# Ternary weights by two comparisons, another order of work around them, and the value half of the up weights issued from ScalarE's queue

## The chip, the cores and the metric

The kernel runs on the 8 cores of one Trainium2 chip. The batch has 16 sequences of 128 tokens; each core computes two of them (b = 0 and b = 1) from its own copy of all weights, and no core talks to another. The metric is the device time in microseconds (us) of the slowest core. Engines are named as the profile names them: PE is TensorE (PEld its weight loads), DVE is VectorE, ACT is ScalarE, POOL is GpSimd, SP is SyncE, which here only issues DMAs. ACT issues a few DMAs too, from a queue of its own.

## The reference, cut to what matters

Four blocks follow each other. Only the first two are touched by the change, apart from one small step of every layer norm.

```
# block 0: gated MLP with quantised activations and ternary down weights
scale = cond @ norm_w.T + 1.0
h = x * (scale * rsqrt(mean(x*x) + 1e-6))
u = h @ up_w.T;  val, gate = split(u, 2)
h = val * gelu(gate)
s  = 127 / max(|h|) per token;      hq = clip(round(h * s), -128, 127) / s
sw = 1 / max(mean(|down_w|), 1e-5); wq = clip(round(down_w * sw), -1, 1) / sw
x = hq @ wq.T + x
# block 1: attention and MLP, both modulated by a condition vector
t = silu(cond @ W_t1.T + b_t1) @ W_t2.T + b_t2
cond6 = silu(t + c_embd) @ W_c.T + b_c         # g1, b1, g2, b2, a1, a2
h = layernorm(x) * g1 + b1; q, k, v = h @ W_qkv.T + b_qkv
x = x + (softmax(q k^T / sqrt(8)) v @ W_o.T + b_o) * a1     # 16 heads of 8
x = x + (gelu((layernorm(x)*g2 + b2) @ W_f1.T + b_f1) @ W_f2.T + b_f2) * a2
# block 2: layernorm with weight, bias, tanh(cond @ lin_w.T + lin_b)
# block 3: x + relu(x @ Wd_b + bd) @ Wu_b + bu, weights made per sequence from 4 MB of wdd, wdu
```

## The kernel before, in words

Everything is resident in SBUF, and each engine runs one program written out by hand. An engine takes its instructions in the order in which the source lists them; semaphores alone tie the engines together. So the order of calls inside each engine's program is the schedule, and an instruction that waits holds up all that stands behind it on its engine.

**Loads.** SP issues, in this order, `small`, the gate half of the up weights (`gateT`, 256 KB), the value half (`valT`, 256 KB), `downT` (256 KB), `wb` (W_t2, W_c and W_qkv, 640 KB), two halves each of `wdd` and `wdu`, then `wc` and `wa`. ACT issues `x`, `cpk` (biases and condition, 9 KB in 128 pieces of 72 bytes) and `rows`.

**Block 0.** PE multiplies the turned tokens with the gate half (`up(0, 1)`, lines 351 to 358) and the value half (`up(0, 0)`); ACT makes the gelu (`gelu`), DVE the product (`hidden`), its largest value (`largest`), the step (`step`) and the rounded fp16 form (`quantise`). PE turns it (`turned_hidden`), ACT copies it out of PSUM (`hqT`), PE multiplies with the ternary weights `down16` (`ternary_down`), and DVE adds x (`first_residual`). The ternary weights come from: ACT's sum of absolute values (line 654), a PE product with ones that spreads the total (`dtot`, line 369), DVE's mean and its reciprocal, an ACT pass that scales and adds a rounding constant (line 666), and two DVE passes that clip (line 848) and subtract the constant (line 851). Sequence 1 takes the same steps later.

**Condition vector.** `vec2` (line 379) multiplies with W_t2; DVE, ACT and POOL make the silu; four products (line 555) give g1, b1, g2, b2 (`cvec`); `gates(b)` gives a1 and a2 of a sequence; `spread` (line 373) spreads bias rows over the partitions, and ACT copies them (`rowb`).

**Norms.** DVE takes statistics (`stats`, `moments`), adds epsilon (`ve`, line 863), POOL takes the power -0.5 (`root`), DVE normalises (`normed`), PE turns the tile (`turned_norm`). There are six such norms: three per sequence.

**Attention and on.** `projections_bias` and `projections` make q, k, v; ACT and DVE split q and k into bf16 parts (`first_parts`, `split_rest`, `second_split`, `third_split`, ACT's `duplicate`), which PE turns (`turned_stacks`, line 450). The products that make block 3's weights (`adapter`, line 415) are laid between the attention's PE steps. `busy` (line 332) are matmuls whose result nobody reads; they keep PE occupied.

## Time and profile before

| | before |
|---|---|
| median of 3 runs | 54.96 us (54.53 to 55.21) |
| profiled execution | 54.3 us |
| its span, slowest core (core 3) | 52.1 us |
| spans of the 8 cores | 51.7 to 52.1 us |
| granted PE clock, mean of a core | 0.988 to 1.000 |
| busy: PE, DVE, ACT, POOL | 82%, 60%, 49%, 40% of the span |
| chain that ended last, by engine | PE 43%, DVE 21%, DMA 10%, issue 9%, ACT 7% |

The span runs from the first to the last instruction of a core; 2.2 us of the profiled execution lie around it. Times in the rows below are counted from the start of the span of core 3. "PE L354" is the instruction of line 354 on PE; a row such as "10.78 1.02 PE L373" starts at 10.78 us and is busy for 1.02 us. Matmuls in float32 run as two instructions. Since matmuls are pipelined, the distance from one row's start to the next one's tells what a step costs PE when it has nothing to wait for.

### The profile page before, as it was taken

Reading aid. Unit: us, or ns where it says so; the run is one execution under the profiler, and the core shown is the slowest. Engines: PE = TensorE matmul, PEld = TensorE weight load, DVE = VectorE, ACT = ScalarE, POOL = GpSimd, SP = SyncE. Lnnn points to the kernel's source line nnn. Section 1 sums busy time; section 2 is a strip of 40 time slices with the busy share of each in tenths; the row PEclk is TensorE's granted clock in tenths of the full one; section 3 lists DMA queues with packets and bytes.
Section 4 is the critical chain, followed back from the end, with each engine's and each line's share of the span. In section 5 each row is a group of like instructions: output and inputs, shape, how many; then the busy total and the mean of one; then the engine's idle time right before and its main releaser. Section 6 shows DMA issues by size and latency. Waiting matters only on the chain.

```text
span 52.1 us, 1252 instructions; the slowest of 8 cores (51.7 to 52.1 us)
## 1 busy us (share of the span) xinstructions
PE 42.6 (82%) x475; PEld 27.8 (53%) x475; DVE 31.2 (60%) x89; ACT 25.5 (49%) x58; POOL 21.0 (40%) x47
## 2 busy tenths in 40 slices
PE   4998849998899976998956895499998999996900
PEld 2333226543958643655616395276784979752800
DVE  2996505847996068077999879786297434541220
ACT  0194057566953368057630769009963656353200
POOL 4956880203040020400399999984040591240000
PEclk9999999999999999999999999999999999999998
DMA  0797979998999999994120001100000000000011
GB/s 0 166 183 212 232 235 363 318 315 296 321 333 384 308 333 350 320 303 173 41 72 0 0 13 50 50 0 13 0 0 0 0 0 0 0 13 0 0 50 50
DMA packets 2648, 7.16 MB, mean 137 GB/s; under 512 B 433, under 2 KB 1361, under 8 KB 2130
## 3 DMA queue, kind: packets, MB, share of 16 engines
q1 hardware_dynamic: 2352, 6.93, 43.8%
q10 hardware_dynamic: 290, 0.14, 1.2%
q8 instruction: 4, 0.07, 0.5%
q14 instruction: 2, 0.02, 0.2%
HBM read 6.68 MB, written 0.13 MB: 131 GB/s over the span
## 4 chain that ended last, share of the span: by engine, by line
PE 43%; DVE 21%; DMA 10%; issue 9%; ACT 7%; SPq 2%; POOLq 1%; POOL 1%; DVEq 0%; ACTq 0%
DMA wup<-valT_dram 10%; PE banks L354 6%; PE banks L502 5%; PE banks L415 5%; DVE nmax L909 5%; PE banks L422 3%; PE banks L435 2%; PE banks L519 2%; DVE mparts L919 2%; ACT probs L721 2%; PE banks L450 2%; DVE stack L898 2%; PE banks L530 2%; PE banks L373 2%; PE banks L510 2%
## 5 line engine op out<-in xcount | busy, mean ns | idle before, releaser
L266 POOL TENSOR_TENSOR rstd<-ve,neghalf 128x1 f32<-128x1 f32 x6 | 3.3, 553 | 10.8 <-DVE ve L863 10.8
L909 DVE TENSOR_REDUCE nmax<-banks 128x8 f32<-128x1024 f32 (+1 forms) x5 | 4.9, 1005 | 1.0 <-PE banks L470 1.0
L721 ACT ACTIVATE probs<-banks 128x1024 f32<-128x1024 f32 x4 | 3.9, 1021 | 2.9 <-PE banks L489 2.9
L354 PE MATMUL banks<-wup,hT 128*128 128x512 f32 x8 | 4.4, 634 | 1.1 <-DMA wup<-valT_dram 0.7
L332 PE MATMUL banks<-sel,identb 128*128 128x512 bf16 x13 | 3.9, 379 | 0.0
L716 ACT COPY qkT<-banks 128x1024 bf16<-128x1024 bf16 x2 | 2.0, 1012 | 3.6 <-PE banks L450 3.6
L276 POOL COPY stack<-stack 128x128 f32<-128x128 f32 x2 | 0.6, 290 | 7.6 <-ACT stack L699 7.6
L337 PE MATMUL banks<-const-bfloat16-1.0 128*128 128x512 bf16 x6 | 2.7, 623 | 0.8 <-PEq L1069 0.8
L502 PE MATMUL banks<-probs,ones_pad 128*32 128x128 f32 x64 | 2.6, 278 | 0.6 <-ACT probs L721 0.5
L450 PE MATMUL banks<-identb,stack 128*128 128x128 bf16 x32 | 2.1, 219 | 1.1 <-DVE stack L898 1.1
L727 ACT ACTIVATE g2T<-banks,cpk 128x128 f32<-128x128 f32 x8 | 2.3, 368 | 1.2 <-PE banks L519 1.2
L450 PEld LDWEIGHTS banks<-identb,stack 128*128 128x128 bf16 x32 | 1.8, 98 | 2.0 <-issue 2.0
L857 DVE BATCH_NORM_STATS2 st<-banks 128x6 f32<-128x128 f32 x4 | 1.2, 299 | 2.7 <-PE banks L514 1.4
L808 DVE SCALAR_TENSOR_TENSOR hid<-banks,rinv,gate 128x512 f32<-128x512 f32 x2 | 1.5, 746 | 2.2 <-PE banks L354 2.2
L868 DVE TENSOR_SCALAR xn<-banks,mv,rstd 128x128 f32<-128x128 f32 x4 | 1.5, 386 | 2.0 <-POOL rstd L266 2.0
L643 ACT ACTIVATE gate<-banks,rinv 128x512 f32<-128x512 f32 x2 | 1.4, 687 | 2.6 <-PE banks L354 2.6
L415 PE MATMUL banks<-wdd,hl 128*32 128x256 f32 x32 | 2.1, 384 | 0.5 <-issue 0.5
L305 POOL TENSOR_TENSOR wf_s<-wc,a_row 128x512 f32<-128x512 f32 x2 | 2.5, 1272 | 0.0
L634 ACT ACT_TABLE_LOAD x1 | 1.3, 1283 | 2.4 <-DVE rows L776 2.4
L354 PEld LDWEIGHTS banks<-wup,hT 128*128 128x128 f32 x8 | 1.2, 189 | 2.3 <-issue 1.5
L519 PE MATMUL banks<-h2T,wc 128*128 128x128 f32 x16 | 2.2, 281 | 0.2 <-ACT h2T L680 0.2
L502 PE MATMUL banks<-probs,v_pad 128*32 128x128 f32 x64 | 2.3, 274 | 0.0
(152 smaller groups left out, 115.9 us busy)
## 6 DMA issues: line engine op xcount, KB each, us to landing
wdd<-wdd_dram SPq DMA_DIRECT2D x2, 1024.0 KB, 11.8
wdu<-wdu_dram SPq DMA_DIRECT2D x2, 1024.0 KB, 17.0
wb<-wb_dram SPq DMA_DIRECT2D x1, 640.0 KB, 7.4
wc<-wc_dram SPq DMA_DIRECT2D x1, 576.0 KB, 18.9
wup<-gateT_dram SPq DMA_DIRECT2D x1, 256.0 KB, 4.1
wup<-valT_dram SPq DMA_DIRECT2D x1, 256.0 KB, 5.4
wdown<-downT_dram SPq DMA_DIRECT2D x1, 256.0 KB, 5.9
wa<-wa_dram SPq DMA_DIRECT2D x1, 256.0 KB, 19.9
```

Of the source, the lines that this page charges most:

```text
L266: pool.tensor_tensor(rstd[:, n, b:b + 1], ve[:, n, b:b + 1], neghalf[:, 0:1], ALU.pow).then_inc(s[f"rstd{k}_ready"], 1)
L305: pool.tensor_tensor(wf2_s[:, b, :, :], wc[:, W_F2:W_F2 + FF].rearrange("p (c d) -> p c d", d=D), a_row[:, b, 1, :].unsqueeze(1).broadcast ...
L332: pe.matmul(bank(b, i, NC * P), identb[:, :], sel[:, :, :].rearrange("p c k -> p (c k)"), start=True, stop=True)
L337: pe.matmul(bank(0, BD, NC * P), one[:, 0:P], one, start=True, stop=True)
L354: pe.matmul(bank(b, j, FF), hT[:, b, :], wup[:, j * FF:(j + 1) * FF], start=True, stop=True).then_inc(s["u_done"], 1)
L415: mm = pe.matmul(cb[j * STRIP:(j + 1) * STRIP, n * S * D:(n + 1) * S * D], hl[:, o:o + STRIP], w[:, i, j, :], start=(i == 0), stop=(i == G ...
L450: mm = pe.transpose(t[:, (w * NC + c) * P:(w * NC + c + 1) * P], stack[:, b, w, hf, JU * c:JU * (c + 1), :].rearrange("p h r -> p (h r)"), ...
L502: mm = pe.matmul(pb[b][c * STRIP:(c + 1) * STRIP, (BA, BB)[den], 0:P], w, probs[:, b, hf, j, c * P:(c + 1) * P], start=(slot == 0), stop=( ...
L519: pe.matmul(hidden_bank(b, c), wc[:, W_F1 + c * D:W_F1 + (c + 1) * D], h2T[:, b, :], start=True, stop=True).then_inc(s["f1_done"], 1)
L721: act.activation(probs[:, b, hf, :, :], pb[b][:, JU * hf:JU * (hf + 1), :], ACT.Exp, scale=SM_SCALE).then_inc(s["probs_ready"], 1)
L727: act.activation(g2T[:, b, c, :], hidden_bank(b, c), ACT.Gelu_apprx_tanh, bias=vec(V_BF1 + c)).then_inc(s["g2_ready"], 1)
L909: dve.tensor_reduce(nmax[:, b, lo:hi], pb[b][:, lo:hi, :].rearrange("p j (c k) -> p j c k", k=P), AX_X, ALU.max, negate=True).then_inc(s[" ...
```

## The change

1. **Loads.** `valT` is issued from ACT's queue, second there, behind `x` and ahead of `cpk` and `rows`. SP's queue is `small`, `gateT`, `downT`, `wt2` (W_t2 alone, 64 KB), `wb` (now 576 KB), and the rest as it was.
2. **Ternary weights.** After the mean, DVE writes `w > mean/2` (float32 in, fp16 out), and a second pass writes `(w < -mean/2) - (w > mean/2)`: the negated ternary weight. The output step is negated too. ACT's scaling pass, the reciprocal, the clip and the subtraction are gone.
3. **Order.** `up(1, 0)` and `spread` move behind the first ternary product; both `gates` and `spread` move ahead of sequence 1's `turned_hidden`; DVE does `hidden(1)` after sequence 0's norm; the four small `hl` instructions move from DVE's start to behind sequence 0's statistics. `rowb` is copied by ACT after sequence 1's `hqT`. POOL makes both gate rows first, sequence 1's before sequence 0's, then both `x1b`.
4. **Epsilon.** It is put into the statistics: `st` is 9 wide, its last three numbers preset by two small memsets, and `bn_aggr` gives variance plus epsilon. The six `ve` instructions are gone.

```diff
-            sp.dma_start(wup[:, 0:FF], t_in["valT"]).then_inc(s["ld_val"], 16)
             sp.dma_start(wdown[:, :], t_in["downT"]).then_inc(s["ld_down"], 16)
+            sp.dma_start(wt2[:, :], t_in["wt2"]).then_inc(s["ld_wt2"], 16)
...
             act.dma_start(x[:, :, :], t_in["x"]).then_inc(s["ld_x"], 16)
+            act.dma_start(wup[:, 0:FF], t_in["valT"]).then_inc(s["ld_val"], 16)
             act.dma_start(cpk[:, :], t_in["cpk"]).then_inc(s["ld_cpk"], 16)
...
-            act.wait_ge(s["wround_ready"], 1)
-            act.activation(down_q[:, :], wdown[:, :], ACT.Copy, bias=ROUND32, scale=wmean[:, 2:3]
-                           ).then_inc(s["wround_ready"], 1)
+            turned_hidden(0)
...
-            dve.tensor_scalar(down_c[:, :], down_q[:, :], ROUND32 + 1.0, ROUND32 - 1.0, ALU.min, ALU.max
-                              ).then_inc(s["wround_ready"], 1)
-            dve.tensor_scalar(down16[:, :, :].rearrange("p c d -> p (c d)"), down_c[:, :], -ROUND32, None, ALU.add
-                              ).then_inc(s["down16_ready"], 1)
+            for n, (f, op) in ((WM_HALF, (0.5, ALU.max)), (WM_NEGHALF, (-0.5, ALU.min)), (WM_NEG, (-1.0, ALU.min))):
+                dve.tensor_scalar(wmean[:, n:n + 1], total, f / (D * FF), f * 1e-5, ALU.mult, op
+                                  ).then_inc(s["wmean_ready"], 1)
+            dve.wait_ge(s["wmean_ready"], 2)
+            dve.tensor_scalar(down_up[:, :], wdown[:, :], wmean[:, WM_HALF:WM_HALF + 1], None, ALU.is_gt
+                              ).then_inc(s["dup16_ready"], 1)
+            dve.wait_ge(s["dup16_ready"], 1)
+            dve.scalar_tensor_tensor(out=down16[:, :, :].rearrange("p c d -> p (c d)"), in0=wdown[:, :],
+                                     scalar=wmean[:, WM_NEGHALF:WM_NEGHALF + 1], in1=down_up[:, :],
+                                     op0=ALU.is_lt, op1=ALU.subtract).then_inc(s["down16_ready"], 1)
...
                 dve.bn_aggr(mv[:, n, b, :], st[:, n, b, :]).then_inc(s[f"mv{n + 1}_ready"], 1)
-                dve.wait_ge(s[f"mv{n + 1}_ready"], b + 1)
-                dve.tensor_scalar(ve[:, n, b:b + 1], mv[:, n, b, 1:2], 1e-5, None, ALU.add
-                                  ).then_inc(s[f"ve{n + 1}_ready"], 1)
...
+                pe.matmul(bank(1, (BD, BC)[b], 2 * D), z2[:, 3, b:b + 1].broadcast_to([P, P]), wb[:, W_C + 4 * D:W_C + 6 * D],
+                          start=True, stop=True).then_inc(s["arow_done"], 1)
...
+            up(1, 0)
+
+            pe.wait_ge(s["ld_wb"], 16)
             pe.wait_ge(s["s2_ready"], 1)
```

PE, from the product with ones to the first ternary product. Before (L354 is `up`, L373 `spread`, L379 `vec2`, L332 `busy`, L387 `turned_hidden(0)`, L394 `ternary_down(0)`):

```order
L369 MATMUL banks<-wmean,ones 128x1 [waits tanb_ready,dsum_ready]
L354 MATMUL banks<-wup,hT 128x512 [waits ld_val,hT_ready]
L373 MATMUL banks<-rows,ident 128x512 [waits ld_rows]
L379 MATMUL banks<-z,wb 128x2 [waits wmean_ready,s1_ready,ld_wb]
L332 MATMUL banks<-sel,identb 128x512
L387 MATMUL banks<-ident,hq 128x128 [waits hq_ready]
L387 MATMUL banks<-ident,hq 128x128 x3
L332 MATMUL banks<-sel,identb 128x512 x2
L394 MATMUL banks<-down,hqT 128x128 [waits hqT_ready,down16_ready]
```

The same place now (L361 is `up`, L547 `vec2`, L339 `busy`, L383 `turned_hidden(0)`, L390 `ternary_down(0)`):

```order
L375 MATMUL banks<-wmean,ones 128x1 [waits dsum_ready]
L339 MATMUL banks<-sel,identb 128x512 x2
L383 MATMUL banks<-ident,hq 128x128 [waits hq_ready]
L383 MATMUL banks<-ident,hq 128x128 x3
L339 MATMUL banks<-sel,identb 128x512
L547 MATMUL banks<-z,wt 128x2 [waits tanb_ready,s1_ready,ld_wt2]
L339 MATMUL banks<-sel,identb 128x512 x2
L390 MATMUL banks<-down,hqT 128x128 [waits hqT_ready,down16_ready]
L390 MATMUL banks<-down,hqT 128x128 x3
L361 MATMUL banks<-wup,hT 128x512 [waits ld_val,hT_ready]
L555 MATMUL banks<-z,wb 128x2 [waits s2_ready,ld_wb]
```

The last `up` moved from ahead of the first ternary product to behind it, and the `spread` left this place.

PE, from sequence 0's projections (L435, L437) to the second ternary product (L394) and the last gates (L404), before:

```order
L435 MATMUL banks<-wb,h1T 128x256 [waits h1T_ready]
L437 MATMUL banks<-wb,h1T 128x128
L387 MATMUL banks<-ident,hq 128x128 [waits hq_ready]
L387 MATMUL banks<-ident,hq 128x128 x3
L404 MATMUL banks<-wb,z 128x256 [waits cvec_ready]
L394 MATMUL banks<-down,hqT 128x128 [waits hqT_ready,down16_ready]
L394 MATMUL banks<-down,hqT 128x128 x3
L404 MATMUL banks<-wb,z 128x256 [waits araw_ready]
L415 MATMUL banks<-wdd,hl 32x256 [waits ld_wdd1,araw_ready,hl_ready]
```

The same place now (L428, L430 are the projections, L397 both gates, L565 `spread`, L383 `turned_hidden(1)`, L421 and L423 sequence 1's bias rows, L390 the second ternary product, L408 the first `adapter` product):

```order
L428 MATMUL banks<-wb,h1T 128x256 [waits h1T_ready]
L430 MATMUL banks<-wb,h1T 128x128
L397 MATMUL banks<-wb,z 128x256 [waits cvec_ready] x2
L565 MATMUL banks<-rows,ident 128x512
L383 MATMUL banks<-ident,hq 128x128 [waits hq_ready,araw_ready]
L383 MATMUL banks<-ident,hq 128x128 x3
L421 MATMUL banks<-rows,ident 128x256 [waits ld_rows,hid_ready]
L423 MATMUL banks<-rows,ident 128x128
L390 MATMUL banks<-down,hqT 128x128 [waits hqT_ready,down16_ready]
L390 MATMUL banks<-down,hqT 128x128 x3
L408 MATMUL banks<-wdd,hl 32x256 [waits ld_wdd1,araw_ready,hl_ready]
```

Gates, `spread` and sequence 1's bias rows now stand between the projections and the second ternary product.

DVE, from the largest value of sequence 0 to sequence 1's product, before (L820 `step`, L836 and L840 the mean and its reciprocal, L829 the fp16 form, L844 the vector after `vec2`):

```order
L814 TENSOR_REDUCE amax<-hid 128x1 [waits hid_ready]
L836 TENSOR_SCALAR wmean<-banks 128x1 [waits dtot_done]
L820 TENSOR_SCALAR s<-amax 128x1 [waits amax_ready]
L840 RECIPROCAL wmean<-wmean 128x1 [waits wmean_ready]
L825 RECIPROCAL qs<-s 128x1 [waits s127_ready]
L826 TENSOR_SCALAR osc<-s,wmean 128x1
L829 TENSOR_SCALAR hq<-hid,qs 128x512 [waits qs_ready]
L844 SCALAR_TENSOR_TENSOR z<-banks,cpk 128x2 [waits vec2_done]
L848 TENSOR_SCALAR down_c<-down_q 128x512 [waits wround_ready]
L851 TENSOR_SCALAR down<-down_c 128x512 [waits wround_ready]
L808 SCALAR_TENSOR_TENSOR hid<-banks,rinv,gate 128x512 [waits u_done,gate_ready]
```

And now (L818, L823, L825 are step, reciprocal and fp16 form, L843 the three means, L846 and L849 the two comparisons, L876 the first residual):

```order
L812 TENSOR_REDUCE amax<-hid 128x1 [waits hid_ready]
L818 TENSOR_SCALAR s<-amax 128x1 [waits amax_ready]
L823 RECIPROCAL qs<-s 128x1 [waits s127_ready]
L825 TENSOR_SCALAR hq<-hid,qs 128x512 [waits qs_ready]
L843 TENSOR_SCALAR wmean<-banks 128x1 [waits dtot_done]
L843 TENSOR_SCALAR wmean<-banks 128x1 x2
L846 TENSOR_SCALAR down_up<-wdown,wmean 128x512 [waits wmean_ready]
L849 SCALAR_TENSOR_TENSOR down<-wdown,wmean,down_up 128x512 [waits dup16_ready]
L832 TENSOR_SCALAR osc<-s,wmean 128x1 [waits wmean_ready,s127_ready]
L855 SCALAR_TENSOR_TENSOR z<-banks,cpk 128x2 [waits vec2_done]
L876 SCALAR_TENSOR_TENSOR x<-banks,osc,x 128x128 [waits osc_ready,y_done]
```

The fp16 form now comes straight after its step, the weights follow it without leaving DVE, and sequence 1's product is no longer ahead of the first residual.

## Rows read from the trace of the kernel before

**Rows 1.** Chain of waits in order of time: start us, us, what.
```profile
1.62 5.42 DMA wup<-valT_dram
7.18 1.10 PE banks L354 x2
...
20.19 1.50 PE banks L415 x24
21.69 1.00 PE banks L450 x16
```
**Rows 2.** Timeline, SP's and ACT's queues at the start: start us, us, engine line.
```profile
1.17 0.41 SPq L208 DMA_DIRECT2D wup<-gateT_dram  x1
1.62 0.42 SPq L209 DMA_DIRECT2D wup<-valT_dram  x1
1.17 0.44 ACTq L629 DMA_DIRECT2D cpk<-cpk_dram  x1
```
**Rows 3.** The page's DMA issues: size, us from issue to landing.
```profile
wup<-gateT_dram SPq DMA_DIRECT2D x1, 256.0 KB, 4.1
wup<-valT_dram SPq DMA_DIRECT2D x1, 256.0 KB, 5.4
wdown<-downT_dram SPq DMA_DIRECT2D x1, 256.0 KB, 5.9
```
**Rows 4.** Busy time by stretch, last three columns: PE clock, DMA share, GB/s.
```profile
3.90:4.20 0.30, 0.30 (x3) 0.28 (x4) 0.27 (x2) 0.30 (x4) 0.00 (x0) 1.00 0.11 21
4.50:5.00 0.50, 0.50 (x3) 0.03 (x1) 0.49 (x2) 0.01 (x1) 0.42 (x2) 1.00 1.16 328
```
**Rows 5.** Timeline, PE, `up(0, 1)` of core 3, then of core 2 with `up(0, 0)`.
```profile
5.38 1.10 PE L354 MATMUL banks<-wup,hT 128*128 128x512 f32 x2 [0.35 <-DMA wup<-gateT_dram]
5.68 2.39 PE L354 MATMUL banks<-wup,hT 128*128 128x512 f32 x4
```
**Rows 6.** Timeline, DVE, from the largest value to sequence 1's product.
```profile
9.18 0.69 DVE L814 TENSOR_REDUCE amax<-hid 128x1 f32<-128x512 f32 x1
10.47 0.49 DVE L829 TENSOR_SCALAR hq<-hid,qs 128x512 f16<-128x512 f32 x1
12.55 0.43 DVE L851 TENSOR_SCALAR down<-down_c 128x512 f16<-128x512 f32 x1
12.89 0.74 DVE L808 SCALAR_TENSOR_TENSOR hid<-banks,rinv,gate 128x512 f32<-128x512 f32 x1
```
**Rows 7.** Timeline, PE with two ACT rows, from the last `up` to the second gates.
```profile
9.84 1.10 PE L354 MATMUL banks<-wup,hT 128*128 128x512 f32 x2
10.78 1.02 PE L373 MATMUL banks<-rows,ident 128*128 128x512 f32 x2
...
13.16 0.38 PE L394 MATMUL banks<-down,hqT 128*128 128x128 f16 x4 [0.35 <-ACT hqT L648]
13.38 1.01 PE L555 MATMUL banks<-z,wb 128*128 128x2 f32 x8
...
15.90 0.60 PE L428 MATMUL banks<-rows,ident 128*128 128x256 f32 x2
16.61 0.70 PE L435 MATMUL banks<-wb,h1T 128*128 128x256 f32 x2
17.37 0.39 PE L387 MATMUL banks<-ident,hq 128*128 128x128 f16 x4
17.79 0.60 ACT L648 ACTIVATE hqT<-banks 128x512 f16<-128x512 f16 x1 [1.23 <-PE banks L387]
18.98 0.70 PE L404 MATMUL banks<-wb,z 128*128 128x256 f32 x2
19.98 0.41 ACT L687 COPY stack<-stack 128x256 bf16<-128x256 bf16 x1
```
**Rows 8.** Timeline, sequence 1's third norm, DVE and POOL.
```profile
45.83 0.15 DVE L863 TENSOR_SCALAR ve<-mv 128x1 f32<-128x1 f32 x1
46.06 0.55 POOL L266 TENSOR_TENSOR rstd<-ve,neghalf 128x1 f32<-128x1 f32 x1 [1.46 <-DVE ve L863]
```

More of the change, by code:

```diff
@@ L50 @@
 ROUND16 = 1536.0
-ROUND32 = 12582912.0
+WM_SUM, WM_NEG, WM_HALF, WM_NEGHALF = range(4)
 SM_SCALE = float(DH) ** -0.5
@@ L94, in build_program @@
         wdown = sb("wdown", [P, FF])
-        down_q = sb("down_q", [P, FF])
-        down_c = sb("down_c", [P, FF])
+        down_abs = sb("down_abs", [P, FF])
+        down_up = sb("down_up", [P, FF], F16)
         down16 = sb("down16", [P, NF, D], F16)
-        wmean = sb("wmean", [P, 3])
+        wmean = sb("wmean", [P, 4])
+        wt2 = sb("wt2", [P, D])
         wb = sb("wb", [P, NWB])
@@ L653, in _ @@
             act.wait_ge(s["ld_down"], 16)
[L654 removed]
+            act.activation(down_abs[:, :], wdown[:, :], ACT.Abs, accum_out=wmean[:, WM_SUM:WM_SUM + 1]
+                           ).then_inc(s["dsum_ready"], 1)
             act.wait_ge(s["ld_cpk"], 16)
@@ L740, in gates @@
             def gates(b):
-                act.wait_ge(s["arow_done"], b + 1)
-                act.copy(a_raw[:, b, :], cb[:, 0:2 * D]).then_inc(s["araw_ready"], 1)
+                act.wait_ge(s["arow_done"], S - b)
+                act.copy(a_raw[:, b, :], bank(1, (BD, BC)[b], 2 * D)).then_inc(s["araw_ready"], 1)
             normed(0, G1, BC, "xn1T_done", h1T, "h1T_ready")
-            turned_hidden(1)
             first_parts(0)
+            gates(1)
             gates(0)
             placed_values(0)
-            gates(1)
+            turned_hidden(1)
+            act.wait_ge(s["spread_done"], 1)
+            act.copy(rowb[:, :], bank(0, BD, 4 * D)).then_inc(s["rowb_ready"], 1)
             duplicate(0)
@@ L777, in _ @@
             dve.memset(ones[:, :], 1.0).then_inc(s["ones_ready"], 1)
+            dve.memset(st[:, :, :, 6:8], 0.0).then_inc(s["eps_ready"], 1)
+            dve.memset(st[:, :, :, 8:9], 1e-5 * D).then_inc(s["eps_ready"], 1)
             dve.wait_ge(s["hl_zero"], 1)
@@ L796, in _ @@
                                   ).then_inc(s["hT_ready"], 1)
-            dve.wait_ge(s["ld_cpk"], 16)
-            for q in range(GD):
-                r = slice(CD * q, CD * (q + 1))
-                h = dve.tensor_scalar(hl[r, WIN + S * q:WIN + S * (q + 1)], cpk[r, V_COND:V_COND + S], 0.1, None,
-                                      ALU.mult)
-                if q >= GD - 2:
-                    h.then_inc(s["hl_ready"], 1)
             def hidden(b):
@@ L964, in _ @@
             moments(0, 0)
+            dve.wait_ge(s["ld_cpk"], 16)
+            for q in range(GD):
+                r = slice(CD * q, CD * (q + 1))
+                h = dve.tensor_scalar(hl[r, WIN + S * q:WIN + S * (q + 1)], cpk[r, V_COND:V_COND + S], 0.1, None,
+                                      ALU.mult)
+                if q >= GD - 2:
+                    h.then_inc(s["hl_ready"], 1)
             dve.wait_ge(s["cvec_done"], 1)
```

120 lines of the change are left out of this document (58 added, 62 removed).

## The prediction, as it was made before the changed kernel had run

> **What bounds the kernel now.** I read the chain of waits first. Its first large piece is no computation: the value half of the up weights, issued at 1.62, ends 5.42 us later at 7.04, and `up(0, 0)` starts at 7.18 [rows 1]. From there to 11.93 us the chain stays on PE, and the timeline shows PE without a gap. Then the chain passes through DVE's two passes that make the ternary weights, and PE again, until `turned_stacks(0)`, the first piece of the attention, at 21.69, behind 1.50 us of `adapter` products that start at 20.19 [rows 1]. Behind this point the change alters nothing but the `ve` instructions (and POOL's order of rows that are wanted late). So the question has three parts: when does `up(0, 0)` start, how long is it from there to the first `adapter` product, and what do the `ve` instructions cost. The granted clock is 0.99 to 1.00 throughout, and PE is never idle long enough in my new schedule (0.5 us at most before the first ternary product, 0.35 us now) for me to expect another.
>
> **The load.** The gate half lands at 1.17 + 4.1 = 5.3 and the value half at 1.62 + 5.4 = 7.0 [rows 2, 3]. The gate half lets `up(0, 1)` start at 5.38 on core 3 and 5.68 on core 2 [rows 5]. PE could start `up(0, 0)` some 0.94 us behind it (the distance of two such products is 10.78 - 9.84 [rows 7]): at 6.3. The wait for the value half therefore costs up to 7.18 - 6.3 = 0.85 us on core 3. On core 2 both products run as one piece of 2.39 us [rows 5], and there next to nothing is to be had; the slowest core decides, and it moves from run to run.
> Is there room to land it earlier? Both halves are 512 KB together, and behind `small` and `x` the 16 DMA engines are mostly full. But between 3.90 and 4.20 us they are busy for 0.11 of the time and move 21 GB/s, against 328 GB/s between 4.50 and 5.00 [rows 4], although the value half was issued at 1.62. This hole lies where the gate half's pieces end and the next load of the same queue begins. Issued from ACT's queue at 1.17, in the place of `cpk` [rows 2], the value half is on offer beside the gate half. What fills the hole comes for nothing; what goes beside the gate half takes engine time from it. The bounds: nothing gained (the hole stays, and 512 KB take as long as ever), and 0.85 us (both there when PE wants them). Filling a hole of some 0.3 to 0.6 us lands the value half by that much earlier, and holds the gate half back by a few tenths. I take **0.45 us**, near the middle.
> The Trainium skill ("DMA: Bandwidth & Descriptors", section "Issuing engines are not separate DMA queues") says that DMAs started from several engines interleave on the same 16 DMA engines, and that only the sequencer's time to start them is saved. By that rule this part brings 0.45 us at most, one place in a queue, and the gate half pays for what the value half gets. The trace agrees that engines are shared, but its hole is time that sharing doesn't explain.
> `downT` moves up to SP's third place (from 2.09 to 1.62); it lands at 8.0 now [rows 3], and ACT's sum is wanted by PE at 9.7 - 0.45. `cpk` goes behind 256 KB: it is first used by ACT near 8.9 and may land 2 us later. ACT's first activations start 0.45 us later for one more issue, with over 1 us of slack before the gelu at 6.58. `wt2`, 64 KB, is ahead of `wb`, which lands at 10 and is wanted at 13. All these count nothing; a late `wt2` or sum would cost its own lateness.
>
> **The ternary weights, with the load as before.** Now: largest value ends 9.87, the fp16 form starts at 10.47 with the mean's three instructions laid between, and the weights wait for ACT's pass, `vec2` and DVE, and end at 12.98 [rows 6]; PE starts the product at 13.16 [rows 7]. New: step and reciprocal (0.14 and 0.15, with 0.05 us gaps) put the fp16 form at 10.25 to 10.74; three mean instructions start 0.07 apart; the first comparison starts at 10.97. It is not in the trace. Its bounds are the one-source passes of 512 numbers, 0.43 and 0.49 [rows 6]: I take 0.46, to 11.43. The second has two tensors: bounds 0.43 and 0.74 (`hid`, two tensors, one of them in PSUM [rows 6]); I take the near one, 0.72, to 12.2. `vec2` is done before (PE 11.3), and the `z` instruction that stood before the weights comes behind them. The product starts at **12.3 instead of 13.16**.
> "VectorE: DVE Perf Modes" of the Trainium skill (section "What auto-detection actually checks") gives its double rate in float32 to one-source passes only; at 0.96 GHz and one number per cycle 512 numbers take 0.53 us beside a fixed part. The pass of 0.43 agrees that one source goes faster.
>
> **PE behind it.** Steps by distances of starts: ternary product 0.22 and four condition products 0.86, from 13.16 and 13.38 [rows 7] and the bias rows that follow them at 14.24; bias rows 0.71, projections 0.76 [rows 7]; a turned norm 0.17, one `busy` 0.22; a `spread` 0.86 and a pair of gates 0.44 (half of its columns); four turned fp16 tiles 0.22.
> New schedule: product 12.30, `up(1, 0)` 12.52, condition products 13.46 (the silu ends near 13.3, since `z` starts at 12.25 and its way took 1.07), last result 14.47. DVE: `cvec` 14.55, norm 14.63 to 14.97 (variance at 13.56, root to 14.2; the four `hl`, 0.75 us, lie in this wait). PE: turned norm 15.02, bias rows 15.19, `busy` 15.9, projections 16.12 (16.61 now [rows 7]). Then two gates 16.88, `spread` 17.76, turned tiles 18.62, bias rows 18.84, and the second ternary product when ACT has copied the turned tiles: 19.0 + 0.05 + 0.60 = 19.65 (that copy took 0.60 [rows 7]), so 19.75. `adapter` starts at 19.97 instead of 20.19. **Gain 0.22 us.** Most of the 0.86 is spent again: `up(1, 0)` and `spread`, 1.8 us, were moved into this stretch, not removed. Against them stand the 1.5 us that PE loses now between the turned tiles (17.37) and `adapter` (20.19), where its own steps need 1.3 of 2.8 us; they will hold work.
> The cover: sequence 1's residual comes 1.2 us later than now, then `third_split(0)` ends near 21.0, and ACT, with `rowb` (0.57) now in between, ends its `duplicate(0)` at 21.05 (L687 starts at 19.98 now [rows 7], then 20.2). `turned_stacks(0)` wants both at 21.47. So 0.4 us of cover is left; what goes beyond it is paid in full.
>
> **Epsilon.** Six `ve` of 0.15 us, each 0.22 us from the end of the variance to POOL's start. Where is it on the path? In the first norm `cvec` ends later; in the second norms PE is held by other products; in sequence 1's third norm DVE, POOL, DVE, PE, ACT follow each other with nothing else [rows 8], and 0.2 us is saved. `bn_aggr` over nine numbers instead of six: bounds nothing and its half again, 0.09; I take nothing. The two memsets at DVE's start lie beside POOL's memset. **Gain 0.20 us.**
>
> **Sum.** 54.3 - 0.45 - 0.22 - 0.20 = 53.4 us for a profiled execution. The median of the runs lies 0.66 above the profiled one: 54.05 us, 0.9 us (1.6%) less than 54.96.
>
> **Rivals.**
> *A, the load pays in full.* The hole is filled, the gate half is not held back, `up(0, 0)` follows `up(0, 1)`, and the second comparison is nearer to 0.43. For it: the 0.11 share in the hole [rows 4], core 2 [rows 5]. Against: 512 KB at 328 GB/s take 1.6 us, with little room. Gain 0.8 + 0.4 + 0.2 = 1.4: 53.55 us. Chance 0.27.
> *B, the transfer is no earlier.* The hole has another cause and stays, or the two halves share what there was: `up(0, 0)` at 7.1. Gain 0.1 + 0.22 + 0.2: 54.45 us. This is what the skill's rule would give. Chance 0.22.
> *C, slower: the gate half comes as late as the value half.* They share engines piece by piece, both land at 7.0, and `up(0, 0)` must wait for `up(0, 1)`, which now begins only then: 7.1 + 0.94 = 8.05, 0.87 later than now. Less the 0.42 of the rest: 0.45 slower, 55.4 us. It decides once the gate half lands after 6.55, since 6.55 + 0.1 + 0.94 = 7.18 + 0.42. Against it: the gate half has a head start while `x` fills ACT's queue. Chance 0.12.
> *D, the cover breaks.* `third_split(0)` or `duplicate(0)` end after 21.9, so that `turned_stacks(0)` starts later than its 21.47 by 0.4 and more; a comparison of 0.74 in place of 0.46 would add 0.3. Gain of the load and epsilon alone, less 0.2: 54.5 us. Chance 0.07.
>
> **How the numbers follow.** The forecast has 0.32. About 2%, 1.1 us, can be told from no change here. Faster by more: A with 0.25 and the forecast's better end with 0.08, 0.33. Slower by more takes C with both halves after 7.6 us: 0.05. Within 2%: 0.62. The range runs from A with its run-to-run difference (53.3) to short of C (55.1); the forecast's own is 53.7 to 54.4.
>
> **What would show it.** Right: `up(0, 0)` starts at 6.5 to 6.9, the first ternary product at 11.7 to 12.0, the first `adapter` product at 19.4 to 19.6, `turned_stacks(0)` straight behind it without a wait, and 0.2 us less between the variance and the third norm. B shows as 7.0 for `up(0, 0)`; C as `up(0, 1)` after 6.5; D as a wait before `turned_stacks(0)`. Wrong altogether: a lower granted clock, or a new wait behind 24 us, where I expect none.

## The result, and the profile after

| | before | after |
|---|---|---|
| median of the executions compared | 54.64 us of 20 (54.17 to 57.77) | 57.78 us of 20 (54.96 to 58.25) |
| ratio, after to before | | 1.017 (95%: 1.013 to 1.021) |
| profiled execution | 54.3 us | 55.16 us |
| spans of its 8 cores | 51.7 to 52.1 us | 51.0 51.7 53.0 51.9 52.6 51.1 52.1 51.8 us |
| busy: PE, DVE, ACT, POOL | 82%, 60%, 49%, 40% | 84%, 59%, 47%, 40% |
| chain, by engine | PE 43%, DVE 21%, DMA 10%, issue 9%, ACT 7% | PE 48%, DVE 22%, DMA 9%, issue 7%, ACT 5% |

The change made the kernel slower: 57.78 us where 54.05 was predicted. The ratio leaves out the executions that are over 1.5% above the fastest, here 14 of the changed kernel's 20, and so understates it. In 12 of the 20 executions of the changed kernel one core at least (three at most) has a span of 55.0 to 56.0 us, and these are cores 1, 2, 3, 4, 5 and 7, now this one and now that, while the best core of the same execution has 50.0 to 51.1. All but one of those 16 long cores have a recorded mean PE clock of 1.000. So the change has two faces: the best cores of its profiled execution (51.0) are shorter than any core of before's (51.7), and the slowest decides. The profiled execution, 55.16, is one of the shortest; no trace of one with a core over 55 was kept, and what happens there is read below from the traces of experiments 2 and 5.

The chain of waits of core 2, the slowest of the profiled execution, in order of time (start us, us, what):

```profile
1.18 4.98 DMA wup<-gateT_dram
6.29 3.56 PE banks L361 x4
...
13.02 0.76 DVE down L849
13.83 0.40 PE banks L390 x4
...
21.47 1.43 PE banks L408 x24
22.90 1.00 PE banks L443 x16
```

In [rows 1] the value half headed the chain and `up(0, 0)` started at 7.18. Now it is the gate half, and both `up(0, *)` products (L361, L354 of before) follow it as one piece of 3.56 us. The page's DMA issues, size and us from issue to landing, against [rows 3]:

```profile
wup<-gateT_dram SPq DMA_DIRECT2D x1, 256.0 KB, 5.0
wup<-valT_dram ACTq DMA_DIRECT2D x1, 256.0 KB, 5.7
wdown<-downT_dram SPq DMA_DIRECT2D x1, 256.0 KB, 6.8
```

The gate half was 4.1 us on its way and is 5.0 now; on the 8 cores it lands 4.5 to 6.1 us after its issue, where it took 3.1 to 4.3. The value half, issued at the same moment (1.18), lands 4.7 to 6.3 us after it, nearly together with the gate half. PE's timeline tells what that does (start us, us, instruction, idle time before it). Core 0, one of the two best (L339 are fillers, the `busy` matmuls whose result nobody reads):

```profile
4.25 0.81 PE L339 MATMUL banks<-sel,identb 128*128 128x512 bf16 x3
5.85 1.95 PE L361 MATMUL banks<-wup,hT 128*128 128x512 f32 x4 [0.79 <-DMA wup<-gateT_dram]
...
11.80 0.40 PE L390 MATMUL banks<-down,hqT 128*128 128x128 f16 x4 [0.26 <-DVE down L849]
...
15.52 0.59 PE L428 MATMUL banks<-wb,h1T 128*128 128x256 f32 x2
...
16.17 1.03 PE L397 MATMUL banks<-wb,z 128*128 128x256 f32 x4
...
19.37 1.50 PE L408 MATMUL banks<-wdd,hl 128*32 128x256 f32 x24
20.80 1.07 PE L443 MATMUL banks<-identb,stack 128*128 128x128 bf16 x16
```

Core 4, with the latest gate half:

```profile
4.41 1.49 PE L339 MATMUL banks<-sel,identb 128*128 128x512 bf16 x3
7.40 1.95 PE L361 MATMUL banks<-wup,hT 128*128 128x512 f32 x4 [1.50 <-DMA wup<-gateT_dram]
```

And core 2:

```profile
4.41 1.49 PE L339 MATMUL banks<-sel,identb 128*128 128x512 bf16 x3
6.29 3.55 PE L361 MATMUL banks<-wup,hT 128*128 128x512 f32 x4 [0.40 <-DMA wup<-gateT_dram]
```

Two separate losses are to be seen. Core 4 is **late**: it waits 1.50 us for the gate half. Core 2 has the gate half at 6.16, but its two up products (four matmul instructions) take 3.55 us instead of 1.95, near **half rate**. Experiment 5 below ties such durations to the lower level of TensorE's clock, 1.2 GHz in the place of 2.4. Of the eight cores only core 2 shows it on the up products in this execution; its three fillers before them are slow too (1.49 us, 0.81 on core 0), but so are those of core 4, whose products run at full rate. Core 2's clock column reads 1.00 over all of it: the duration is what gives it away.

Where the rest of the time goes can be read from three distances, which the first loads don't disturb. The first two start at the four small products that directly follow both up products (L369 now, L362 before); the third ends where SP issues the output.

| | before | after | predicted |
|---|---|---|---|
| small products to first ternary product | 4.95 | 4.06 | 0.86 less |
| small products to first `adapter` product | 11.98 | 11.64 | 0.22 less |
| `turned_stacks(0)` to the output's issue | 27.88 | 27.77 | 0.20 less |

Each agrees on the eight cores to 0.03 us. What follows the issue, 2.4 to 2.6 us, is the output's transfer. No edit touches it, and it varies by itself: it takes up to 2.6 us in the profile of before, and 2.4 to 2.5 in those of the changed kernel and of experiments 2 and 8, whose last part is that of before. The expectations below count to the end of the span (30.5 before, 30.2 now) and so take some of it in.

The computing path has become 0.34 + 0.11 = 0.45 us shorter. Cores 0 and 5 (51.0 and 51.1 us) gained at the load too: their up products are done at 7.73 and 7.77, against 7.82 to 8.21 before. What the other cores lose, they lose before the second up product ends.

### The profile page after: what moved, and what is told of

Its sections match the earlier page's. It is cut to its first block, busy times and chain, and to the rows that moved or that the text cites. A ratio compares the mean times of both kernels' runs of the same rounds, so it can differ in the third digit from the quotient of the medians.

```text
span 53.0 us, 1261 instructions; the slowest of 8 cores (51.0 to 53.0 us)
## 1 busy us (share of the span) xinstructions
PE 44.7 (84%) x477; PEld 28.7 (54%) x477; DVE 31.4 (59%) x86; ACT 24.9 (47%) x57; POOL 21.0 (40%) x47
## 4 chain that ended last, share of the span: by engine, by line
PE 48%; DVE 22%; DMA 9%; issue 7%; ACT 5%; POOLq 1%; POOL 1%; SPq 1%; DVEq 0%; ACTq 0%
DMA wup<-gateT_dram 9%; PE banks L361 8%; PE banks L495 5%; PE banks L408 5%; DVE nmax L911 5%; PE banks L415 3%; DVE mparts L921 2%; PE banks L512 2%; PE banks L428 2%; ACT probs L721 2%; PE banks L443 2%; DVE stack L900 2%; PE banks L421 2%; PE banks L523 2%; PE banks L397 2%
## 5 line engine op out<-in xcount | busy, mean ns | idle before, releaser
L267 POOL TENSOR_TENSOR rstd<-mv,neghalf 128x1 f32<-128x1 f32 x6 | 3.3, 554 | 11.4 <-DVE mv L866 11.4
L361 PE MATMUL banks<-wup,hT 128*128 128x512 f32 x8 | 5.8, 838 | 0.4 <-DMA wup<-gateT_dram 0.4
L339 PE MATMUL banks<-sel,identb 128*128 128x512 bf16 x15 | 5.4, 429 | 0.0
L648 ACT ACTIVATE gate<-banks,rinv 128x512 f32<-128x512 f32 x2 | 1.4, 687 | 4.2 <-PE banks L361 4.2
L361 PEld LDWEIGHTS banks<-wup,hT 128*128 128x128 f32 x8 | 1.8, 258 | 2.3 <-issue 2.3
```

Of the source, the lines that this page charges most:

```text
L267: pool.tensor_tensor(rstd[:, n, b:b + 1], mv[:, n, b, 1:2], neghalf[:, 0:1], ALU.pow).then_inc(s[f"rstd{k}_ready"], 1)
L339: pe.matmul(bank(b, i, NC * P), identb[:, :], sel[:, :, :].rearrange("p c k -> p (c k)"), start=True, stop=True)
L361: pe.matmul(bank(b, j, FF), hT[:, b, :], wup[:, j * FF:(j + 1) * FF], start=True, stop=True).then_inc(s["u_done"], 1)
```

## The experiments

Each kernel ran on a chip beside executions of before on the same chip; ratios are to those, with a 95% interval. Experiments 1 to 4 shared one chip, on which the kernel before had a median of 54.62 us (of 29); beside the changed kernel it had 54.64.

**1. The value half back behind the gate half, all else as changed.**

```diff
 sp.dma_start(wup[:, FF:2 * FF], t_in["gateT"])...
+sp.dma_start(wup[:, 0:FF], t_in["valT"])...
 sp.dma_start(wdown[:, :], t_in["downT"])...
 act.dma_start(x[:, :, :], t_in["x"])...
-act.dma_start(wup[:, 0:FF], t_in["valT"])...
```

> The changed kernel with the value half of the up weights back in SP's queue, third, behind the gate half; cpk is again second in ACT's queue. Everything else as changed. Theory L (the load made it slower: the gate half, delayed by sharing the DMA engines, starts the first product late, and on some cores PE, idle before it, keeps the lower clock into the products): the gate half's product starts at 5.1 to 5.7 us on all cores, the value half's at 6.8 to 7.2, the first adapter product at 19.6 to 19.8, spans 51.0 to 51.5, time 53.5 to 54.0 us (ratio to before 0.985 to 0.99) with few executions at 57 and above. Rival O (the new order or the comparisons made it slower): time stays at 55 to 56 us, and the distance from the value half's product to the first adapter product is over 13.0 us.

Measured: median 54.24 us of 13 executions, ratio 0.996 (0.992 to 1.000), spans 50.5 to 51.7 us. The gate product starts at 4.80 to 5.69 again. The distances of the computing path stay: 11.64 and 27.78. So this one load costs 3.5 us (57.78 to 54.24). Without it the rest of the change takes the median 0.4 us under before's, as its path promises; that is 0.2 us above the range expected, and the ratio, whose interval ends at 1.000, barely shows it.

**2. The value half on ACT's queue in the kernel before, nothing else.** The same two lines the other way.

> The kernel before with one edit: the value half is issued from ACT's queue, second, ahead of cpk. Theory L: the gate half's product starts at 5.8 to 7.4 us as in the changed kernel, the value half's directly behind it, slowest core over 53 us, time 55.5 to 56.5 us in its better executions (ratio 1.02 to 1.03) and many executions at 58 us and above. Rival O: no slower than before, ratio 0.99 to 1.00.

Measured: median 58.88 us of 7, ratio 1.037 (1.026 to 1.047), worst core 56.7 us. PE's timeline of that core 1:

```profile
4.69 1.49 PE L331 MATMUL banks<-sel,identb 128*128 128x512 bf16 x3
6.96 3.75 PE L353 MATMUL banks<-wup,hT 128*128 128x512 f32 x4 [0.78 <-DMA wup<-gateT_dram]
...
11.58 2.08 PE L353 MATMUL banks<-wup,hT 128*128 128x512 f32 x2
...
13.74 1.99 PE L353 MATMUL banks<-wup,hT 128*128 128x512 f32 x2
```

All four up products, eight matmuls, run at about half rate here, up to 15.6 us; a single up product took 1.10 in [rows 7] and takes 2.08 and 1.99 here. The first `adapter` product starts at 24.98 instead of 20.19. And core 6 of the same execution:

```profile
4.22 0.81 PE L331 MATMUL banks<-sel,identb 128*128 128x512 bf16 x3
6.95 3.65 PE L353 MATMUL banks<-wup,hT 128*128 128x512 f32 x4 [1.92 <-DMA wup<-gateT_dram]
```

Its fillers (L331) took 0.81 us, a full rate; then PE stood still for 1.92 us, and what came next was at half rate. The load alone makes both losses, without any of the other edits.

**3. The changed kernel with more fillers while it waits.**

```diff
-busy(3)
+busy(8)
```

> The changed kernel with 8 instead of 3 of the matmuls that nobody reads ahead of the first up product. It parts the two costs of the late gate half. If the lower clock is the larger part (theory C): PE is kept at work until 6.0 (higher clock) or 7.1 (lower clock), no core computes its up products at twice their duration any more, the executions at 57 to 58 us vanish, median 55.0 to 55.3 us although the products start up to 0.3 us later where the gate half was early. If the clock plays no part: the same spread of executions as the changed kernel, all some tenths slower, median about 58 us.

Measured: median 54.66 us of 12, ratio 1.003 (0.999 to 1.008), no core over 54.2 us in any execution. The timeline of core 6:

```profile
4.40 2.48 PE L339 MATMUL banks<-sel,identb 128*128 128x512 bf16 x8
6.79 1.96 PE L361 MATMUL banks<-wup,hT 128*128 128x512 f32 x4
```

No core's pair of up products takes more than 1.96 us. Over all executions, spans of 53 us and more are 47 of 160 in the changed kernel, 2 of 96 here, 3 of 104 in experiment 1, and 10 of 232 in the kernel before that ran beside them. The gate products still start late, at 6.37 to 7.31. This splits the loss: of the 3.5 us between the changed kernel and experiment 1, 3.1 (57.78 to 54.66) are the half rate, and only 0.4 (54.66 to 54.24) the lateness itself. The median is even under the 55.0 to 55.3 expected.

**4. Experiment 1 with two fillers more** (`busy(5)`).

> The kernel of the first run (value half back in SP's queue) with 5 instead of 3 of the matmuls that nobody reads ahead of the first up product. If the clock at the first products is a matter of PE idling between 5.0 and 7.2 us, the cores that now begin at the lower clock gain a few tenths and the rare executions above 56 us vanish: median 53.5 us, ratio 0.98. If it is not: the same as the first run or 0.1 us slower.

Measured: median 54.21 us of 12, ratio 0.991 (0.987 to 0.995). The 53.5 expected missed: the median of experiment 1 is the same, 54.24. Where the gate half comes early, more fillers give little; only the one execution in 13 at 57.51 has no counterpart here (highest 55.69).

**5. The changed kernel with the value half third in ACT's queue, behind `cpk`.**

```diff
 act.dma_start(x[:, :, :], t_in["x"])...
-act.dma_start(wup[:, 0:FF], t_in["valT"])...
 act.dma_start(cpk[:, :], t_in["cpk"])...
+act.dma_start(wup[:, 0:FF], t_in["valT"])...
```

> The changed kernel with ACT's queue in the order x, cpk, value half (the value half third instead of second). Theory S (the two halves share the DMA engines from the moment both are on offer, so the gate half lands late in the measure in which the value half overlaps it): the overlap shrinks by one place of 0.45 us, the gate half's product starts at 5.3 to 6.3 us instead of 5.8 to 7.4, fewer cores with up products of twice their duration, time 54.3 to 55.3 us. Rival Q (a load of this size in ACT's queue delays SP's, wherever it stands): as the changed kernel, slowest gate product at 7.0 to 7.4 us and executions at 58 us.

Measured: median 57.66 us of 5, ratio 1.053 (1.044 to 1.062). Both expectations missed, and usefully. Its page:

```profile
wup<-gateT_dram SPq DMA_DIRECT2D x1, 256.0 KB, 3.4
wdown<-downT_dram SPq DMA_DIRECT2D x1, 256.0 KB, 6.9
wup<-valT_dram ACTq DMA_DIRECT2D x1, 256.0 KB, 7.1
```

Issued 0.47 us later and behind `cpk`, the value half no longer delays the gate half, which lands after 3.4 us (3.3 to 4.0 on the eight cores). It now lands together with `downT`, the load behind the gate half in SP's queue, and its own product is late: 8.29 to 9.24. The granted clock of the slowest core, 5, by stretches of 1 us (third from the right; the column of PE's busy time comes first):

```profile
8.00:9.00 1.00, 0.14 (x1) 0.17 (x2) 0.00 (x0) 0.45 (x1) 0.00 (x0) 1.00 1.12 358
9.00:10.00 1.00, 1.00 (x2) 0.13 (x2) 0.00 (x0) 0.28 (x2) 0.00 (x0) 0.56 1.00 302
10.00:11.00 1.00, 1.00 (x3) 0.41 (x3) 0.22 (x1) 0.00 (x0) 0.00 (x0) 0.50 0.92 308
```

PE's timeline of the same core:

```profile
5.69 1.03 PE L361 MATMUL banks<-wup,hT 128*128 128x512 f32 x2
8.86 1.80 PE L361 MATMUL banks<-wup,hT 128*128 128x512 f32 x2 [2.14 <-DMA wup<-valT_dram]
...
11.53 2.08 PE L361 MATMUL banks<-wup,hT 128*128 128x512 f32 x2
```

Here the clock column does show it: PE waited 2.14 us for the value half, the clock fell to 0.50, the 1.2 GHz level, and an up product took 2.08 us, the duration of experiment 2. That ties the doubled durations to the clock. It is a tie by duration alone where the column reads 1.00.

**6. Experiment 1 with `cpk` behind `rows` in ACT's queue**, to see whether `cpk` makes the hole in the loads.

> The kernel of the first run (value half back in SP's queue) with ACT's queue in the order x, rows, cpk: the 128 pieces of 72 bytes are issued at about 2.4 instead of 1.2 us. If these pieces make the hole between the gate and the value half (DMA busy for 0.1 of 3.9 to 4.2 us in the kernel before): the value half lands 0.3 to 0.6 us earlier, its product starts at 6.5 to 6.9 us, time 53.6 to 53.9. If the hole belongs to the change from one load to the next in a queue: value half's product at 6.8 to 7.4 as in the first run, time 54.0 to 54.3, provided that cpk still lands before 8.8 us.

Measured: median 54.36 us of 4, ratio 0.989 (0.980 to 0.999), but on the six cores that wait for the value half its product starts at 6.95 to 8.39, no earlier. The hole of [rows 4] is still there on core 3, at its old place:

```profile
3.90:4.20 0.30, 0.30 (x3) 0.28 (x4) 0.27 (x2) 0.29 (x2) 0.00 (x0) 1.00 0.00 0
```

Each of the other seven cores has such a stretch too, with a share under 0.2 somewhere between 3.9 and 5.0 us. So `cpk` is not its cause. What is, stays open.

**7. The kernel before with the epsilon edit alone.**

```diff
+dve.memset(st[:, :, :, 6:8], 0.0)
+dve.memset(st[:, :, :, 8:9], 1e-5 * D)
-dve.bn_stats(st[:, n, b, :], src)
+dve.bn_stats(st[:, n, b, 0:6], src)
-dve.tensor_scalar(ve[:, n, b:b + 1], mv[:, n, b, 1:2], 1e-5, None, ALU.add)
-pool.tensor_tensor(rstd..., ve[:, n, b:b + 1], neghalf[:, 0:1], ALU.pow)
+pool.tensor_tensor(rstd..., mv[:, n, b, 1:2], neghalf[:, 0:1], ALU.pow)
```

> The kernel before with one edit: epsilon in the statistics, the six small DVE instructions gone. The prediction's step: nothing before turned_stacks(0), 0.20 us behind it. The changed kernel and the first run show 30.2 us from turned_stacks(0) to the end against 30.5 before. If that is this edit, the distance is 30.2 here too, and the time is 0.2 to 0.3 us (0.4 to 0.5%) under the kernel before: ratio 0.995. If it is POOL's or ACT's new order, the distance stays at 30.4 to 30.5 and the ratio at 1.00.

Measured: median 54.35 us of 6, ratio 0.989 (0.980 to 0.999). The distance from the small products to `adapter` is 11.81, 0.17 less, and from `turned_stacks(0)` to the output's issue 27.62, 0.26 less. Together 0.43 us, where 0.20 was predicted.

**8. The kernel before with the two comparisons alone**, the order on PE left as it was.

```diff
-act.activation(down_q, wdown, ACT.Copy, bias=ROUND32, scale=wmean[:, 2:3])
-dve.tensor_scalar(down_c, down_q, ROUND32 + 1.0, ROUND32 - 1.0, ALU.min, ALU.max)
-dve.tensor_scalar(down16, down_c, -ROUND32, None, ALU.add)
+dve.tensor_scalar(down_up, wdown, wmean[:, 2:3], None, ALU.is_gt)
+dve.scalar_tensor_tensor(out=down16, in0=wdown, scalar=wmean[:, 3:4], in1=down_up,
+                         op0=ALU.is_lt, op1=ALU.subtract)
```

> The kernel before with the ternary weights made by the two comparisons, straight behind the fp16 form on DVE, and ACT's pass, the reciprocal, the clip and the subtraction gone; no instruction is moved on PE. The prediction held that the first ternary product is released by the weights. PE comes to it 0.35 us early in the kernel before, so it can start at most 0.35 us earlier: first vector product to first ternary product 4.6 to 4.7 us instead of 4.95, vector product to first adapter product 11.7 to 11.9 instead of 11.98, time 0.1 to 0.3 us less, ratio 0.995 to 1.00. Rival: DVE runs the comparisons while PE waits for nothing of DVE, ACT's copy of the turned tiles is the last to come, and both distances stay.

Measured: median 54.99 us of 10, ratio 0.998 (0.992 to 1.003). An earlier ternary product was expected, or, by the rival, the same; the distance from the small products to it is 5.13, more than the 4.95 of before. The timeline of core 3, DVE with ACT and PE:

```profile
11.24 0.48 DVE L839 TENSOR_SCALAR down_up<-wdown,wmean 128x512 f16<-128x512 f32 x1
11.75 0.75 DVE L842 SCALAR_TENSOR_TENSOR down<-wdown,wmean,down_up 128x512 f16<-128x512 f32 x1
...
12.42 0.21 DVE L846 SCALAR_TENSOR_TENSOR z<-banks,cpk 128x2 f32<-128x2 f32 x1
...
12.67 0.20 ACT L665 ACTIVATE z<-z 128x2 f32<-128x2 f32 x1 [1.85 <-DVE z L846]
12.78 0.58 ACT L648 ACTIVATE hqT<-banks 128x512 f16<-128x512 f16 x1
...
13.51 0.38 PE L394 MATMUL banks<-down,hqT 128*128 128x128 f16 x4 [0.53 <-ACT hqT L648]
```

The weights are ready at 12.50, but the small `z` instruction now stands behind both comparisons on DVE, ACT's tanh of `z` waits for it, and `hqT`, queued behind the tanh on ACT, is the other input of the product. [Rows 7] already named it: the product of before waited for `<-ACT hqT L648`, not for the weights. The comparisons pay only with the new order, in which ACT copies `hqT` ahead of `z`.

**9. Experiment 4, with POOL's rows as in before** (gate row, bias, gate row, bias).

```diff
-gate_rows(1)
-gate_rows(0)
-residual_bias(0)
-residual_bias(1)
+gate_rows(1)
+residual_bias(1)
+gate_rows(0)
+residual_bias(0)
```

(`x1b` waits for its own bias row, and PE for both `x1b`.)

> The kernel of the fourth run (value half back in SP's queue, 5 filler matmuls) with POOL's row work interleaved again as in the kernel before: each x1b straight behind its own rows. In the changed kernel and the first run DVE's second mparts cast takes 0.96 us instead of 0.72 and ends with POOL's wf product, which ends 11.95 us behind turned_stacks(0) instead of 11.80. If the cast is held by that POOL product, and the product by POOL's pause of 0.14 us ahead of the x1b pair, the cast ends 0.15 us earlier and turned_stacks(0) to the end takes 30.05 us instead of 30.20: time 0.15 us under the fourth run, ratio 0.985 to 0.99. If the cast's length comes from something else, 30.2 stays.

Measured: median 53.88 us of 13, ratio 0.993 (0.989 to 0.998), against before's 54.73 of 25. `turned_stacks(0)` to the output's issue is 27.61 instead of 27.77. Sequence 1's cast of the maxima on DVE and POOL's weight row, core 3, first of experiment 4:

```profile
31.06 2.51 POOL L313 TENSOR_TENSOR wf_s<-wc,a_row 128x512 f32<-128x512 f32 x2
...
32.63 0.98 DVE L921 CAST mparts<-nmax 128x16 bf16<-128x16 f32 x1
```

and of this one:

```profile
30.49 2.50 POOL L313 TENSOR_TENSOR wf_s<-wc,a_row 128x512 f32<-128x512 f32 x2
...
32.29 0.73 DVE L921 CAST mparts<-nmax 128x16 bf16<-128x16 f32 x1
```

The cast ends at 33.61 and 33.02, each 0.03 to 0.04 us behind POOL's rows (33.57 and 32.99): the earlier POOL is done, the shorter the cast. This version is faster than the changed kernel, and by 0.2 to 1.1% faster than before.

**10. The kernel before with epsilon and two fillers more.**

> The kernel before with the epsilon edit and 5 filler matmuls, nothing else: what the changed kernel is worth without its load, its order and its comparisons. By the traces the order and the comparisons are worth 11.85 - 11.64 = 0.21 us, less the 0.15 us given back behind 24 us. So this kernel should lie 0.05 to 0.1 us above the fourth run and 0.2 us above the ninth, ratio 0.988 to 0.993. If the order were worth more than the traces show, the gap to the ninth would be over 0.4 us.

Measured: median 54.37 us of 12, ratio 0.994 (0.990 to 0.997). By the ratios to before on the same chip these two small edits get as much as experiment 9 does (0.993). By the medians they lie 0.49 us above it, more than the 0.2 that the traces explain and more than the 0.4 that would speak for a larger worth of the order. The runs don't settle which is right.

**11. Experiment 1 with `downT` in ACT's queue, second.** Another 256 KB beside the gate half, and nothing of it wanted by the first products.

```diff
 sp.dma_start(wup[:, 0:FF], t_in["valT"])...
-sp.dma_start(wdown[:, :], t_in["downT"])...
 act.dma_start(x[:, :, :], t_in["x"])...
+act.dma_start(wdown[:, :], t_in["downT"])...
```

> The first run's kernel with downT, not the value half, issued second in ACT's queue (SP: small, gate half, value half, wt2, wb). Another load of the same 256 KB beside the gate half. If two loads on offer together share the DMA engines whatever they hold, gate half and downT land together at 5.5 to 7 us, the value half after 7.5, the first product starts at 5.8 to 7 us and the value half's after 7.6: time 56 us and more. If the value half itself was the trouble (its half of the same tile), the gate half lands at 5.3 as before and the time is that of the first run, 54.0 to 54.5.

Measured: median 58.08 us of 5 (56.35 to 58.76). The gate half lands 3.5 to 5.8 us after its issue, `downT` 4.2 to 6.1, and the value half after 5.9 to 6.8, so that its product starts at 7.7 to 8.6. Its page, of core 6:

```profile
wdown<-downT_dram ACTq DMA_DIRECT2D x1, 256.0 KB, 6.0
wup<-gateT_dram SPq DMA_DIRECT2D x1, 256.0 KB, 5.7
wup<-valT_dram SPq DMA_DIRECT2D x1, 256.0 KB, 6.8
```

So another load of 256 KB beside the gate half delays it too, and it isn't the value half itself that did. But the delay is less regular: five cores have the gate half after 5.1 to 5.8 us, and three after 3.5 to 4.0, as in before. The time is also raised by the late value half, so the two can't be parted here.

## Why the prediction failed, step by step

**The load: the step that failed first.** It said that "what fills the hole comes for nothing", and took a gain of 0.45 us between bounds of 0 and 0.85; a loss was left to rival C with 0.12. Measured: the first up product starts at 5.85 to 7.40 us instead of 5.11 to 5.69, and the value product directly behind it, 0.94 later. What decides is when the second of the two starts: 7.0 on average before, and 6.8 to 8.3 after. Cores 0 and 5, at 6.8, got part of the gain that was forecast; the other cores lost, or gained nothing. The bound below should have been a loss: the two loads are issued together and land together, so the *first* of them to be wanted pays for the second, and the product order (gate, then value) had been made for the one-queue order. Experiments 2 and 11 show it on either kernel and with either load, 5 shows the value half pairing with another load once its place in the queue has changed. The hole that the gain was to come from is not filled everywhere: on cores 3 to 6 a stretch with a share under 0.2 is left, on core 3 later than before (cores 0, 1, 2 and 7 show none):

```profile
4.20:4.50 0.30, 0.30 (x3) 0.24 (x3) 0.00 (x0) 0.30 (x4) 0.00 (x0) 1.00 0.47 14
4.50:5.00 0.50, 0.50 (x3) 0.21 (x2) 0.49 (x2) 0.36 (x3) 0.26 (x2) 1.00 0.06 25
```

The engines' share falls to 0.06 and they move 25 GB/s between 4.50 and 5.00, with both halves issued at 1.18. Rival C had the right mechanism and named its sign, `up(0, 1)` after 6.5, which five of the eight cores show (6.53 to 7.40). But it was held too rare, and its price was too low, since it stopped at lateness.
The Trainium skill ("DMA: Bandwidth & Descriptors", "Issuing engines are not separate DMA queues") has DMAs of several engines interleave on the same 16. Experiments 2, 5 and 11 agree: what is on offer together lands together, within 0.1 to 1.1 us. The prediction saw that "the gate half pays for what the value half gets", and left this out of its sum; rival B took the same rule as next to nothing either way.

**The clock: the larger part, and not in the sum at all.** The prediction said of PE that it "is never idle long enough in my new schedule … for me to expect another" clock. So the sum has no term for it. It was blind in two ways. It took 0.5 us as PE's longest wait, by its own landing times; on seven of the eight cores the wait for the gate half is 0.71 to 1.56 us. And [rows 5] held the sign already: core 2 of before ran its two first up products in 2.39 us where 1.95 is the full rate. This was read as "both products run as one piece", with nothing to be had, when 0.44 us of it was lost rate; that core's mean clock was 0.988. So the lower rate reached into the up products on some cores before the change. In the profiled execution of experiment 8, where the loads are those of before, two cores even take 3.36 and 3.62 us. What the load does is to make it frequent and long: spans of 53 us and more are 47 of 160 with it, and 10 of 232 in the kernel before. Experiment 3 prices it: 3.1 of the 3.5 us.
Which core it hits isn't settled. Core 4 of the changed kernel stood idle for 1.50 us and then ran at full rate; core 2 stood for 0.40 and ran at half rate, though both had slow fillers of 1.49 us; core 6 of experiment 2 stood for 1.92 behind fast fillers and ran at half rate. So the length of the wait alone doesn't decide. The Trainium skill ("TensorE: Matmul & The Clock Gate", "What's actually happening") says that the gate's moment, against a kernel's own start, varies from run to run; the wandering of the long core over 12 executions agrees with that, though no run here shows it directly.

**Ternary weights: right.** The first ternary product comes 0.89 us earlier behind the small products; 0.86 was predicted. The comparisons took 0.49 and 0.75 us on core 0; 0.46 and 0.72 were taken. The weights are what the product waits for now (`<-DVE down L849` on core 0), as predicted. But before they were not: [rows 7] has the product wait for ACT's copy `hqT`. So the new order mattered more than was said: with the comparisons and without it (experiment 8) the product comes 0.18 us later. The two-source pass costs half as much again as the one-source pass.

**PE behind it: right in kind, a third too small.** Most of the 0.89 is spent again before `adapter`, as foreseen, and 0.34 is left; 0.22 was predicted. The missing 0.12 is the balance of small steps on core 0: the projections take 0.65 us (15.52 to 16.17) instead of 0.76, the ternary product and two steps behind it are 0.03 to 0.05 better each, and the last step, from the second ternary product to `adapter`, is 0.31 instead of 0.22. `turned_stacks(0)` follows `adapter` without a wait on all cores, so rival D didn't come.

**Epsilon: one term too small, and another left out.** In the first norm the prediction hid it behind `cvec`, and in the new order that holds. Core 0 of the changed kernel, where the root is done at 13.78 and `cvec`, which the normalisation follows on DVE, only at 14.16:

```profile
13.22 0.56 POOL L267 TENSOR_TENSOR rstd<-mv,neghalf 128x1 f32<-128x1 f32 x1 [0.44 <-DVE mv L866]
13.99 0.17 DVE L977 TENSOR_TENSOR cvec<-banks,cpk 128x8 f32<-128x8 f32 x1 [0.28 <-PE banks L555]
14.08 0.34 DVE L870 TENSOR_SCALAR xn<-x,mv,rstd 128x128 f32<-128x128 f32 x1
```

In the old order (experiment 7) the first norm does give 0.17. Behind `turned_stacks(0)` 0.20 us was predicted and experiment 7 measures 0.26: 0.17 from sequence 1's third norm, where the prediction had its 0.20, and 0.1 from sequence 1's second norm, which it counted as bound by PE. In the changed kernel only 0.11 of this shows, because POOL's new order takes 0.16 back: it holds DVE's cast (experiment 9). The prediction called these rows "wanted late" and put them at nothing. The chain in the last norm, core 2 of the changed kernel, against [rows 8]:

```profile
46.89 0.20 DVE L866 BATCH_NORM_AGGREGATE mv<-st 128x2 f32<-128x9 f32 x1
47.16 0.55 POOL L267 TENSOR_TENSOR rstd<-mv,neghalf 128x1 f32<-128x1 f32 x1 [1.46 <-DVE mv L866]
```

Nine numbers take DVE 0.20 us where six took 0.18, so taking nothing for it was nearly right.

**The sum.** For the computing it claimed 0.42 us, and the chip gave 0.45. That it comes so near is partly luck: 0.12 too little before `adapter` and 0.06 too little for epsilon stand against POOL's 0.16, which was not in the sum. For the load it claimed 0.45 us gained, and the chip took about 0.4 in lateness and 3.1 in clock. "Wrong altogether" named a lower granted clock, and that is what came, though the column shows it only in some traces.

## What to carry to other kernels

A second queue is no second road: here a load put beside the one that is wanted first delayed that one. So keep a critical load alone at the head, and what comes next behind it in the same queue, unless a trace shows that it is free. Where TensorE waits for its first weights, cover the wait with throwaway matmuls that last until the latest core has them, and compare the duration of one shape over the cores before trusting a clock of 1.00. Look at the spread over cores and executions, not at the profiled one alone: this one was 2.6 us below its own median. And end a distance at an instruction: the end of the span takes in the output's transfer, which here would have made 0.43 us of epsilon into 0.6.

## What the runs showed of the hardware that was not expected

- Four float32 matmul instructions of 128 x 512 take 1.95 us, or 3.36 to 3.75 us, at the start of the same program, on different cores of one execution, and lengths between (2.19 and 2.39 in the profile of before). A late load is not needed for it: the profiled execution of experiment 8 has it on two cores (3.36 and 3.62), and shows no wait before them. The clock column can read 1.00 over the slow ones (experiment 2) or 0.50 (experiment 5).
- The gate half lands 4.1 to 6.1 us after its issue with the value half in the other queue (the changed kernel and experiment 2), and 2.9 to 4.3 us with it behind in its own (before and experiment 1). Two loads of 256 KB issued together from two queues land within 0.1 to 1.1 us of each other.
- A cast of 16 numbers a partition on DVE takes 0.17 us (sequence 0 in the changed kernel, begun while POOL stood between two passes), but 0.73 to 0.98 us when POOL is in a two-tensor pass over 512, and ends when POOL's does (experiment 9). The Trainium skill ("SBUF — State Buffer", "SBUF: two separate sides") describes a pair of ports that DVE and GpSimd hold in turn for a whole instruction; the ends, 0.03 us apart, agree.
- The 16 DMA engines stand nearly still (a share under 0.2) for 0.3 to 0.5 us, mostly between 3.9 and 5.0 us, with half a megabyte issued: on six cores of before, on four of the changed kernel and on all eight of experiment 6. No run here found the cause.
